# The last feed-forward stage of a two-layer kernel: fp32 matmuls, the knot on GpSimd, token-major output

**Profile.** How to read it: one execution, slowest core, us unless ns; L and a number is a source line. 1 busy time by engine, 2 the same in 40 slices (tenths; PEclk the granted TensorE clock), 3 DMA queues, 4 the chain that set the end, 5 groups by cost and what they waited for, 6 DMA issues and landing times.

```text
span 381.8 us, 10062 instructions
## 1 busy us (share of the span) xinstructions
PE 313.7 (82%) x3259; PEld 282.6 (74%) x3259; DVE 305.4 (80%) x803; ACT 239.2 (63%) x557; POOL 154.5 (40%) x253
## 2 busy tenths in 40 slices
PE   5878587787877799999999999999986775657655
PEld 4877465565556699999999999999975665557654
DVE  3788779999976886878787879784827778998985
ACT  3577486676662676767676767673553486767663
POOL 3556647878861410010101100102334769975430
PEclk9699979999996899999999999999999987898989
DMA  7315000000000000000000000000000000000001
GB/s 258 128 42 203 1 3 2 4 1 0 0 3 0 2 1 2 1 2 3 0 1 0 0 0 3 0 3 0 3 2 1 0 0 3 0 14 16 27 15 41
DMA packets 3345, 7.46 MB, mean 20 GB/s; under 512 B 368, under 2 KB 2416, under 8 KB 3184
## 3 DMA queue, kind: packets, MB, share of 16 engines
q1 hardware_dynamic: 3312, 7.06, 5.6%
HBM read 6.01 MB, written 1.05 MB: 18 GB/s over the span
## 4 chain that ended last, share of the span: by engine, by line
PE 53%; DVE 21%; issue 16%; ACT 5%; POOL 3%; DMA 1%; DVEq 1%; POOLq 0%; SPq 0%; ACTq 0%
PE ps L451 20%; PE ps L465 6%; PE ps L476 4%; PE ps L478 3%; PE ps L477 3%; DVE arena_f L1057 3%; PE ps L271 2%; PE ps L588 2%; DVE arena_r L1317 2%; DVE arena_f L1295 2%; PE ps L273 2%; PE ps L272 2%; DVE rowmax L1047 2%; DVE arena_f L1311 1%; DVE arena_f L1301 1%
## 5 line engine op out<-in xcount | busy, mean ns | idle before, releaser
L815 ACT ACTIVATE arena_f<-ps 128x176 f32<-128x176 f32 x160 | 50.8, 319 | 47.1 <-PE ps L451 44.9
L1375 POOL COPY mean<-meanvar 128x2 f32<-128x2 f32 (+1 forms) x32 | 7.9, 247 | 152.7 <-DVE meanvar L990 140.7
L1152 DVE SCALAR_TENSOR_TENSOR arena_f<-arena_f,wexp,ps 128x176 f32<-128x176 f32 x160 | 59.3, 392 | 9.5 <-ACT arena_f L815 6.0
L451 PE MATMUL ps<-gu_hi,xT_hi 128*128 128x352 f32 x160 | 58.5, 365 | 3.7 <-DVE arena_f L1152 3.7
L451 PE MATMUL ps<-gu_hi,xT_lo 128*128 128x352 f32 x160 | 53.4, 334 | 0.0
L451 PE MATMUL ps<-gu_lo,xT_hi 128*128 128x352 f32 x160 | 53.1, 332 | 0.0
L1160 DVE TENSOR_TENSOR arena_r<-ps,arena_r 128x512 fp32r<-128x512 f32 x64 | 39.6, 622 | 8.0 <-ACT arena_r L821 5.9
L271 PE MATMUL ps<-xT_hi,w_hi 128*128 128x256 f32 (+1 forms) x56 | 19.6, 350 | 26.2 <-DVE xT_lo L1001 14.6
L821 ACT CAST arena_r<-ps 128x512 fp32r<-128x512 f32 x64 | 33.9, 535 | 7.2 <-PE ps L465 3.7
L465 PE MATMUL ps<-const,arena_f 128*128 128x128 f32 x224 | 35.2, 276 | 0.0
L451 PEld LDWEIGHTS ps<-gu_hi,xT_hi 128*128 128x128 f32 x160 | 31.5, 197 | 4.5 <-DVE arena_f L1152 4.2
(11 more groups left out here) (150 smaller groups left out, 933.9 us busy)
## 6 DMA issues: line engine op xcount, KB each, us to landing
arena_f<-in_gu SPq DMA_DIRECT2D x1, 1760.0 KB, 7.5
arena_f<-in_ctx SPq DMA_DIRECT2D x8, 128.0 KB, 2.5
out<-x SPq DMA_DIRECT2D x8, 128.0 KB, 1.9
arena_f<-in_down SPq DMA_DIRECT2D x1, 896.0 KB, 5.6
x<-in_x SPq DMA_DIRECT2D x1, 768.0 KB, 6.1
arena_f<-in_w SPq DMA_DIRECT2D x1, 517.0 KB, 6.9
arena_f<-in_w SPq DMA_DIRECT2D x1, 384.0 KB, 3.3
const<-in_const SPq DMA_DIRECT2D x1, 261.5 KB, 4.9
```

Source lines behind the costliest of these rows:

```text
L451: mm = pe.matmul(ps[:, bank_of(i, u), 0:UW], a[:, s, i * P:(i + 1) * P], b[:, u * UW:(u + 1) * UW], start=(k == 0), stop=(k == 2))
L815: act.activation(silu[:, b], ps[:, b, 0:INTER], ACT.Silu).then_inc(S["silu_done"], 1)
L1152: dve.scalar_tensor_tensor(out=hid[:, i, u * INTER:(u + 1) * INTER], in0=silu[:, bank_of(i, u)], scalar=wexp[:, s, i, u:u + 1], in1=ps[:, ...
```

**Starting point.**

| | before |
|---|---|
| time, median of 3 runs | 386.95 us (385.17 to 387.5) |
| span of the profiled execution | 381.8 us |
| mean granted TensorE clock | 0.945 |
| busy PE / DVE / ACT / POOL, of the span | 82% / 80% / 63% / 40% |
| 340 to 350 us: PE, DVE, ACT, POOL busy | 6.03, 8.86, 7.53, 6.24 us |
| 350 to 360 us: PE, DVE, ACT, POOL busy | 6.39, 9.67, 7.56, 2.59 us |

**Reference program.**

```python
h = quant(layernorm(x) @ w1 + b1)              # 128 -> 512
lo = table_x[knot(h)]                          # knot at or below h
y = gelu_at(lo) + (h - lo) / 0.25 * (gelu_at(lo + 0.25) - gelu_at(lo))
y = quant(y)                                   # identity above 4, 0 below -4
x = x + quant(y @ w2 + b2)                     # 512 -> 128
```

**Modification.** The up and down weights move out of the shared weight array into `wff`, which is loaded on its own and used as plain fp32, without high and low parts. The biases come as rows (a high and a low one) and enter the accumulation by a matmul against ones. `n` is made by one activation of 1024 columns and not by four of 256; the knot `base` is found on GpSimd by adding and subtracting a large constant, the remainder `frac` on VectorE from `n` and `base`. Both GELU values are written to SBUF (`low`, `rise`), and their difference is taken on VectorE. The down product takes `y` as the stationary operand, so that its output is token-major; the transposes back, the low parts and the `keep_warm` matmuls of this block are gone. The last pair is worked as two single tiles (`ITEMS`).

```diff
-W_DOWN = W_UP + FF
...
+F_UP, F_DOWN = 0, FF
+F_COLS = 2 * FF
+BIAS_ROWS, BIAS_LO = 64, 32
+B_UP, B_DOWN = 0, FF
+B_COLS = FF + P
...
+def ff_items():
+
+    whole = [(2 * g, 2) for g in range(NPAIR - 1)]
+    return whole + [(NT - 2, 1), (NT - 1, 1)]
+
+
+ITEMS = ff_items()
+NITEM = len(ITEMS)
+
+
+def two_layers(nc, x_d, ctx_d, w_d, wff_d, bias_d, gu_d, down_d, const_d, out_d):
...
+        wff = sb("wff", [P, F_COLS])
+        bias_raw = sb("bias_raw", [BIAS_ROWS, B_COLS])
+        bias_r = sb("bias_r", [BIAS_ROWS, B_COLS], F32R)
+        ones_r = sb("ones_r", [BIAS_ROWS, PW], F32R)
+        fT = sb("fT", [P, 2, PW])
+        n_, base_, frac_, rise_, y_, yq_, oq_ = carve(arena_f[:, 7808:], [2 * 1024] * 6 + [2 * PW])
+        n_i = n_.bitcast(I32).rearrange("p (s n) -> p s n", s=2)
+        base = base_.rearrange("p (s n) -> p s n", s=2)
+        frac = frac_.rearrange("p (s n) -> p s n", s=2)
+        rise = rise_.rearrange("p (s n) -> p s n", s=2)
         y_i = y_.bitcast(I32).rearrange("p (s n) -> p s n", s=2)
-        oq = oq_.rearrange("p (s n) -> p s n", s=2)
+        yq = yq_.rearrange("p (s n) -> p s n", s=2)
         oq_i = oq_.bitcast(I32).rearrange("p (s n) -> p s n", s=2)
-        yq_hi_, yq_lo_ = carve(arena_r, [2 * 1024] * 2)
-        yq_hi = yq_hi_.rearrange("p (s c n) -> p s c n", s=2, c=FC)
-        yq_lo = yq_lo_.rearrange("p (s c n) -> p s c n", s=2, c=FC)
-        b_q = sb("b_q", [P, FC + 1])
         quarter = sb("quarter", [P, 1])
+        low = k1T.rearrange("p (s n) -> p s n", s=2)
+        half_knot = sb("half_knot", [P, 1])
...
+            sp.dma_start(bias_raw[:], bias_d).then_inc(S["bias_in"], 16)
...
-            for g in range(NPAIR):
-                sp.wait_ge(S["x4_ready"], 2 * g + 6)
-                sp.dma_start(out_d[:, 2 * g:2 * g + 2, :], x[:, 2 * g:2 * g + 2, :]).then_inc(S["out_done"], 16)
-            sp.wait_ge(S["out_done"], 16 * NPAIR)
+            sp.dma_start(wff[:], wff_d).then_inc(S["wff_in"], 16)
+            for k, (t, nt) in enumerate(ITEMS):
+                sp.wait_ge(S["x4_ready"], k + 1)
+                sp.dma_start(out_d[:, t:t + nt, :], x[:, t:t + nt, :]).then_inc(S["out_done"], 16)
+            sp.wait_ge(S["out_done"], 16 * NITEM)
...
+            def ff_turn(k):
+                t, nt = ITEMS[k]
+                pe.wait_ge(S["fxn_ready"], t // 2 + 1)
+                if k >= 1:
+                    pe.wait_ge(S["fT_kept"], k)
+                for i in range(nt):
+                    mm = pe.transpose(ps[:, 7, i * P:(i + 1) * P], xn[:, t // 2 % 2, t % 2 + i, :], ident)
                 mm.then_inc(S["fxT_done"], 1)
+            def ff_up(k):
+                n = ITEMS[k][1] * P
+                pe.wait_ge(S["fT_kept"], k + 1)
+                if k >= 1:
+                    pe.wait_ge(S["n_ready"], k)
                 for c in range(FC):
+                    at = c * n
+                    o = ps[:, at // 512, at % 512:at % 512 + n]
+                    pe.matmul(o, bias_r[:, B_UP + c * P:B_UP + (c + 1) * P], ones_r[:, 0:n], start=True, stop=False)
+                    mm = pe.matmul(o, wff[:, F_UP + c * P:F_UP + (c + 1) * P], fT[:, k % 2, 0:n], start=False, stop=True)
+                mm.then_inc(S["up_done"], 1)
+
+            def ff_down(k):
+                nt = ITEMS[k][1]
+                n = nt * P
+                pe.wait_ge(S["yq_ready"], k + 1)
+                if k >= 1:
+                    pe.wait_ge(S["oq_ready"], k)
+                for i in range(nt):
+                    o = ps[:, 6, i * P:(i + 1) * P]
+                    pe.matmul(o, ones_r[:, 0:P], bias_r[:, B_DOWN:B_DOWN + P], start=True, stop=False)
+                    for c in range(FC):
+                        mm = pe.matmul(o, yq[:, k % 2, c * n + i * P:c * n + (i + 1) * P],
+                                       wff[:, F_DOWN + c * P:F_DOWN + (c + 1) * P], start=False, stop=(c == FC - 1))
                 mm.then_inc(S["fd_done"], 1)
...
-            ff_turn(0, 0)
+            pe.wait_ge(S["bias_ready"], 2)
+            pe.wait_ge(S["ones_set"], 1)
+            pe.wait_ge(S["wff_in"], 16)
+            ff_turn(0)
             scores1(NPAIR - 1, 1)
             p1_turn(NPAIR - 2, 0)
-            ff_up(0, 0)
+            ff_up(0)
             values1(NPAIR - 2, 0)
             p1_turn(NPAIR - 1, 1)
-            ff_turn(1, 1)
-            pe.wait_ge(S["adiff"], NPAIR)
-            ff_up(1, 1)
+            ff_turn(1)
+            ff_up(1)
             values1(NPAIR - 1, 1)
-            steps(pe, 0, 2, NPAIR - 2, NPAIR + 2, feed)
+            ff_turn(2)
+            pe.wait_ge(S["x3_ready"], NT)
+            for k in range(NITEM + 1):
+                if k + 2 < NITEM:
+                    ff_up(k + 2)
+                if k + 3 < NITEM:
+                    ff_turn(k + 3)
+                if k >= 1:
+                    ff_down(k - 1)
 
...
             act.copy(w_hi[:, W_EARLY:W_COLS], wraw[:, W_EARLY:W_COLS]).then_inc(S["w_hi_ready"], 1)
+            act.wait_ge(S["bias_in"], 16)
+            act.copy(bias_r[:, B_UP:B_UP + FF], bias_raw[:, B_UP:B_UP + FF])
+            act.activation(bias_r[:, B_DOWN:B_COLS], bias_raw[:, B_DOWN:B_COLS], ACT.Copy,
+                           scale=QUANT).then_inc(S["bias_hi"], 1)
             steps(act, 1, 2, NPAIR - 2, NPAIR, keep_projections)
...
+            def ff_keep(k):
+                n = ITEMS[k][1] * P
+                act.wait_ge(S["fxT_done"], k + 1)
+                if k >= 2:
+                    act.wait_ge(S["up_done"], k - 1)
+                act.copy(fT[:, k % 2, 0:n], ps[:, 7, 0:n]).then_inc(S["fT_kept"], 1)
+
+            def ff_n(k):
+                n = ITEMS[k][1] * P
+                act.wait_ge(S["up_done"], k + 1)
+                if k >= 2:
+                    act.wait_ge(S["frac_ready"], k - 1)
+                act.activation(n_i[:, k % 2, 0:FC * n], ps_[:, 0:FC * n], ACT.Identity,
+                               bias=half_knot[:], scale=QUANT).then_inc(S["n_ready"], 1)
+
+            def ff_gelu(k):
+                m = ITEMS[k][1] * P * FC
+                s = k % 2
+                act.wait_ge(S["base_ready"], k + 1)
+                if k >= 2:
+                    act.wait_ge(S["y_ready"], k - 1)
+                act.activation(low[:, s, 0:m], base[:, s, 0:m], ACT.Gelu,
+                               scale=1 / QUANT).then_inc(S["glo_done"], 1)
+                act.activation(rise[:, s, 0:m], base[:, s, 0:m], ACT.Gelu, scale=1 / QUANT,
                                bias=quarter[:]).then_inc(S["ghi_done"], 1)
+            def ff_yq(k):
+                m = ITEMS[k][1] * P * FC
+                act.wait_ge(S["y_ready"], k + 1)
+                if k >= 2:
+                    act.wait_ge(S["fd_done"], k - 1)
+                act.copy(yq[:, k % 2, 0:m], y_i[:, k % 2, 0:m]).then_inc(S["yq_ready"], 1)
+
+            def ff_oq(k):
+                n = ITEMS[k][1] * P
+                act.wait_ge(S["fd_done"], k + 1)
+                if k >= 2:
+                    act.wait_ge(S["x4_ready"], k - 1)
+                act.copy(oq_i[:, k % 2, 0:n], ps[:, 6, 0:n]).then_inc(S["oq_ready"], 1)
+
+            ff_keep(0)
...
+            ff_keep(1)
+            ff_n(1)
+            ff_keep(2)
+            act.wait_ge(S["ak_staged"], NPAIR)
+            for k in range(NITEM + 2):
+                if k < NITEM:
+                    ff_gelu(k)
+                if 1 <= k <= NITEM:
+                    ff_yq(k - 1)
+                if k + 2 < NITEM:
+                    ff_n(k + 2)
+                if k + 3 < NITEM:
+                    ff_keep(k + 3)
+                if k >= 2:
+                    ff_oq(k - 2)
...
             split_weights_low(slice(W_EARLY, W_COLS), 2)
+            dve.wait_ge(S["bias_hi"], 1)
+            lo = slice(BIAS_LO, BIAS_ROWS)
+            dve.tensor_tensor(bias_r[lo, B_UP:B_UP + FF], bias_raw[lo, B_UP:B_UP + FF],
+                              bias_r[lo, B_UP:B_UP + FF].bitcast(F32), ALU.subtract).then_inc(S["bias_ready"], 1)
+            dve.scalar_tensor_tensor(out=bias_r[lo, B_DOWN:B_COLS], in0=bias_raw[lo, B_DOWN:B_COLS], scalar=QUANT,
+                                     in1=bias_r[lo, B_DOWN:B_COLS].bitcast(F32), op0=ALU.mult,
+                                     op1=ALU.subtract).then_inc(S["bias_ready"], 1)
             steps(dve, 1, 2, NPAIR - 2, NPAIR, keep_projections)
...
+            def ff_frac(k):
+                m = ITEMS[k][1] * P * FC
+                s = k % 2
+                dve.wait_ge(S["base_ready"], k + 1)
+                if k >= 2:
+                    dve.wait_ge(S["rise_ready"], k - 1)
+
+                dve.scalar_tensor_tensor(out=frac[:, s, 0:m], in0=n_i[:, s, 0:m], scalar=KNOT / 2, in1=base[:, s, 0:m],
+                                         op0=ALU.add, op1=ALU.subtract).then_inc(S["frac_ready"], 1)
+
+            def ff_diff(k):
+                m = ITEMS[k][1] * P * FC
+                s = k % 2
+                dve.wait_ge(S["ghi_done"], k + 1)
```

(200 more changed lines are left out.)

22 lines of the change are left out of this document (removed).

**After the run.** Change in run time: +7.4%.

The changed kernel is slower. It takes 413.9 us (median, 411.69 to 417.37) where the kernel before took 386.06 us beside it: a ratio of 1.0743, 95% interval 1.0666 to 1.0821. The profiled execution has a span of 409.9 us, 28.1 us more than before.

The account below looks back on a forecast made before the run. The prediction took VectorE and GpSimd together to bound the kernel where the change acts. Steps -5, end -2 and start +4.5 gave about -2.5 us, so 384.5 us, 8 times in 10 between 377 and 393.

Parts of the forecast that it names:

- a small gain, 384.5 us: Whole kernel: 384.5 us expected; chances 0.38 faster by over 1%, 0.32 within 1%, 0.30 slower by over 1%.
- sixteen fp32 blocks: TensorE in the changed stage: blocks at no more than 0.30 us, 4.8 us per step, below the other engines.
- over 9: TensorE per step at half clock: the 4.8 us of fp32 blocks become over 9 us.
- the second step that failed: Changed stage: TensorE's 4.8 us per step stays below the 6.5 to 7.2 us of VectorE with the knot.
- The strongest other way named in the prediction: Stage start: without warm-up matmuls the clock halves, TensorE paces first steps, near 392 us; slower by over 1% had 0.30.
- +4.5 us: Stage start: first knot near 314 us instead of 310.7, VectorE waiting before the last attention step; about +4.5 us, partly hidden.
- estimated at 1.5 to 2 us from a copy: GpSimd's knot of 1024 columns: 1.5 to 2 us, judged by a copy of 256 columns taking 0.40 us.
- 6.5 to 7.2 us per step: VectorE's steady step with the knot: 0.6 to 1.3 us less than 7.8, about -5 us over five steps.
- the 2 us that the prediction gave to the halved items and the missing transpose: End of the stage: halved items and the missing transpose save 2 us more.

**Why the prediction was wrong.**

**The main cause.** The prediction expected a small gain, 384.5 us; the kernel took 413.9 us, 7.4% more than before. The cause is TensorE: its load, and the wait that the new order of work gives it at the start. The change gave it the two products as plain fp32, and bias matmuls besides, in a stage in which it had been idle a third of the time, and took away the matmuls that filled its waits. With the products in a single fp32r pass, the bias matmuls left out and VectorE's last attention steps put first, the kernel (whose result then lacks the biases and some precision) took 381.6 us, 0.996 of the kernel before, and the whole loss was gone, with every other part of the change in place and the granted clock at 0.50 from 320 us to the end. So the low clock costs time only because TensorE is so heavily loaded. That run shows what the three make together; the runs below give parts of it, and their gains overlap and do not add up. ("Less" is meant against the changed kernel, by the ratios to the kernel before that ran beside each, times 383 us; the intervals of the ratios leave each of these differences uncertain by some 3 us.)

**What a pair costs TensorE.** This is the step that failed. The prediction put sixteen fp32 blocks at no more than 0.30 us, 4.8 us per pair, and so kept TensorE below the other engines. The blocks were right at full clock: four up products of 0.63 us and two groups of down products of 1.09 are 4.7 us. Left out were the six bias matmuls (four of 0.31 and two of 0.26, 1.8 us), so a pair is 6.5 us and not 4.8, against about 2.9 before (24 matmuls, 0.12 us apart). At half clock it is 4 x (0.51 + 1.15) + 2 x (0.40 + 2.00) = 11.4 us, where the prediction said "over 9". With single-pass products alone the kernel took 397.7 us, 13 less, although the clock was at half from 320 to 390 us.

**The waits between the products.** This is the second step that failed: the prediction compared engine loads as if they overlapped. They don't: with one place in PSUM for each product, the up product has to wait for `n` of the item before, and the down product for an output copy that stands behind `n` in ScalarE's stream. So up product, `n`, copy and down product run one after another. TensorE waited up to 1.6 us before a down product, 8.6 us in all. With a second place for each product those waits were gone from the trace, and the kernel took 398.1 us, 14 less. That is more than the 8.6 us, and it hangs on the clock: four executions at a mean granted clock of 0.92 to 0.93 took 396.0 to 398.2 us, and the profiled one, at 0.89, took 410.1, 1.071 of the kernel before, where the changed kernel had 1.074. How the 14 us divide is open. This serial chain was visible in the diff and was not read.

**The clock.** The strongest other way named in the prediction, a clock at half with TensorE pacing, is what came, but it was given only to the first steps and a time of 392 us. In the changed kernel the granted clock was 0.50 from 330 to 340 us, after TensorE had stood idle for 14.2 us, and again 0.50 from 370 to 380 us. With matmuls that nobody reads in those waits it was 1.00 from 350 to 390 us and the kernel took 402.6 us, 8 less, though TensorE had more to do. The Trainium skill, page "TensorE: Matmul & The Clock Gate", section "What's actually happening", says that the default state is throttled and that activity releases the throttle. The trace agrees as far as the clock was low after the long wait. But idle time is not all of it, for the clock was also low while TensorE was busy for 10.00 us of 10: at 0.66 between 340 and 350 us in the run with the added matmuls, at 0.50 in one window of the run with the knots on VectorE and one of the run with the attention steps first, and at 0.50 in three windows running of the profiled execution with two PSUM places.

**The start.** The prediction put +4.5 us on it, for the knot in GpSimd's stream and the last attention step behind it. VectorE's last add to `x` came 9.6 us later than before (331.1 for 321.5), because VectorE waited 6.63 and 4.22 us for two knots ahead of it, and TensorE stood idle behind it. The mechanism was right and its size was off: the knot was estimated at 1.5 to 2 us from a copy and measured 3.64. A second chain was not seen, though: the last add stands in VectorE's stream behind the whole interpolation of the first pair, which needs ScalarE's GELU values, and these come only after the second up product. With the knots on VectorE (0.69 us each but the first) the difference of these values began at 321.5 us, against 321.2 in the changed kernel, VectorE waited 4.80 us for it, and TensorE's idle time was 10.2 us instead of 14.2. The third up product began 3.7 us earlier, and the kernel still took 412.3 us; in the profiled execution the clock then stayed at half until 360 us. With VectorE's last attention steps put first, 0.85 us of that idle time was left.

**The slow knot is not what paces the changed kernel.** The nine knots (seven of 3.64 us or little more, two of 1.92) are the most conspicuous new item of GpSimd, but the run with the knots on VectorE takes them all off it and gains nothing (a ratio of 1.0774 for 1.0743), and in the run at 381.6 us they are all there. Here they matter at the start alone. That holds only as long as TensorE is the slower one. In the run at 381.6 us GpSimd was busy 9.6 us of 10 from 320 to 350 us, five of its seven knots of 1024 columns took 4.6 to 4.7 us, and VectorE waited up to 4.2 us for a knot: once TensorE is light, knot and centrings on GpSimd pace together with VectorE.

**The expected gain on VectorE was real and did not count.** The prediction gave 6.5 to 7.2 us per step instead of 7.8. Once TensorE was light, three steps of VectorE from 340 us on (from the end of one pair's interpolation to the next) took 6.7, 7.0 and 5.9 us. In the changed kernel it was busy 3.8 to 7.1 us of 10 between 350 and 400: the engine that had been the bottleneck was relieved, and another had become one. With light products, too, the kernel was only level with the one before, for its first pair was late: VectorE finished its interpolation at 329.5 us, against 321.0 before.

**What stays open.** The price of the start by itself: with VectorE's attention steps put first and nothing else, four executions took 399.9, 401.2, 411.8 and 413.4 us, split by the granted clock (0.91 and 0.87). Nor is it shown how the loss divides between the products, the bias matmuls, the single places in PSUM and the clock. Why the clock stays at half under a busy TensorE was not settled. No run tests the 2 us that the prediction gave to the halved items and the missing transpose.

**What to carry to other kernels.**

Before work is moved off a bottleneck, add up what the change gives every other engine, with each small instruction (a bias by matmul took 0.51 us here at the half clock, as long as a data product of one pass), at the lower clock as well as the full one, and along the chain of buffers: a product with one place in PSUM cannot start until what reads that place is done, and that reader may stand behind other work in its stream. Look at the granted clock in every stretch before a gain is put down to one cause. And a new slow instruction is no culprit until a run without it is faster; once the true bottleneck is gone, it can become the next one.

**What the runs showed of the hardware.**

- A bias matmul of 64 rows and 256 columns, in turn with fp32 products, took 0.31 us before the next matmul started, at full clock (0.51 at half), where the fp32r matmuls of the kernel before followed each other every 0.12 us.
- GpSimd's add and subtract on 1024 int32 columns with an fp32 result took 3.64 us, more than its difference of two fp32 tensors (2.59 in the kernel before); VectorE did the same in 0.69, with the knots moved there.
- VectorE and GpSimd did not always exclude each other. The Trainium skill, page "SBUF — State Buffer", section "Who interferes with whom", says that a VectorE instruction with two SBUF inputs contends with a GpSimd instruction that reads SBUF. For GpSimd's differences and centrings the traces agree: in the kernel before VectorE's last step of the interpolation took 2.79 us beside a difference, where a like instruction took 1.21, and in the changed kernel the second step of a centring took 1.37 us on GpSimd, where it took 0.61 undisturbed. For the knot they say both. In the changed kernel VectorE's difference at 349.51 us ran its undisturbed 1.23 us wholly inside a knot (347.61 to 351.24), which took its undisturbed 3.63; for these two the measurement decides, and neither held the other up. In the run at 381.6 us knots took 4.60 us and VectorE's last step of the interpolation inside one of them 1.94 us instead of 1.21. What makes the difference is open.
